# Eight small sums of weights in other places of the VectorE order

## What was changed

The groups of units are numbered anew, so that units 0 and 1 are the first group and units 2 to 4 the second. The sums of units 0 and 1 move from step 10 to steps 6 and 8 and no longer wait for the check of the weights. The sums of units 2 to 4 stay in step 9. Two of the four sums of units 5 to 7 move from behind the first pair into step 10. One operation on the statistics of the last batch moves from step 6 to step 10. The first pair waits for one group instead of two.

```diff
-SUM_UNITS = (slice(2, 5), slice(0, 2), slice(5, 8), slice(8, 10), slice(10, 11), slice(0, 2))
+SUM_UNITS = (slice(0, 2), slice(2, 5), slice(5, 8), slice(8, 10), slice(10, 11), slice(0, 2))
...
-            return SUMS * ((2, 2, 3, 3, 4, 5, 5)[pair_of(n)] if pair_of(n) < 7 else len(SUM_UNITS) if n + 1 >= 3 * NU else 5)
+            return SUMS * ((1, 2, 3, 3, 4, 5, 5)[pair_of(n)] if pair_of(n) < 7 else len(SUM_UNITS) if n + 1 >= 3 * NU else 5)
...
-                dve.wait_ge(w_checked, (9, 9, 10, NU, NU, NU)[g])
+                if g > 0:
+                    dve.wait_ge(w_checked, (9, 10, NU, NU, NU)[g - 1])
...
                     if n == NU:
-                        weight_sums(2)
+                        weight_sums(2, (2, 4))
...
                     row_sums_lo(1, 1)
                     variance2(2)
-                    row_stats2(3, (0,))
+                    weight_sums(0, (1, 3))
                 if n == 8:
                     weights_check(9)
                     hidden_lo(n)
+                    weight_sums(0, (2, 4))
                     weights_check(10)
                 if n == 9:
-                    weight_sums(0, (1, 3))
-                    hidden_lo(n)
-                    weight_sums(0, (2, 4))
-                if n == 10:
-                    shift2(2)
                     weight_sums(1, (1, 3))
                     hidden_lo(n)
                     weight_sums(1, (2, 4))
+                if n == 10:
+                    shift2(2)
+                    weight_sums(2, (1, 3))
+                    hidden_lo(n)
+                    row_stats2(3, (0,))
                     V.reduce_sum(oddp[:, :], odd[:, :], AX.X).then_inc(odd_summed, 1)
```

More of the change, by code:

```diff
@@ L918, in weight_sums @@
                 u = SUM_UNITS[g]
-                home = (W_sums[:, 0:3, :, :], W_sums01_early[:, :, :, :], W_sums[:, 3:6, :, :], W_sums[:, 6:8, :, :],
+                home = (W_sums01_early[:, :, :, :], W_sums[:, 0:3, :, :], W_sums[:, 3:6, :, :], W_sums[:, 6:8, :, :],
                         W_sums01[:, 2:3, :, :], W_sums01[:, 0:2, :, :])[g]
```

## The computation

```python
def _L0_ffn_ref(x, gate_w, up_w, down_w, gate_s, up_s, down_s):
    xf = x.reshape(b * s, h)
    g = jnp.einsum('th,ih->ti', xf, gate_w) * gate_s
    u = jnp.einsum('th,ih->ti', xf, up_w) * up_s
    hdn = jax.nn.silu(g) * u
    out = jnp.einsum('ti,hi->th', hdn, down_w) * down_s
    return out.reshape(b, s, -1)
...
x = x + jnp.tanh(g_xattn[0]) * _L0_xattn_ref(_layernorm(x, axis=-1), ctx_1024, ...)
x = x + jnp.tanh(g_ffn[0]) * _L0_ffn_ref(_layernorm(x, axis=-1), ...)
```

## Where the time went without the edit

| | |
|---|---|
| median of 3 runs | 304.84 us (304.2 to 304.96) |
| the profiled execution, its own time | 304.81 us |
| its span in the trace | 303.1 us |
| TensorE matmuls, busy | 294.0 us, 97% of the span |
| VectorE, busy | 251.7 us, 83% |
| ScalarE, busy | 161.3 us, 53% |
| granted TensorE clock, mean | 0.996 |

### Profiler output for the unedited kernel

The page is one execution under the profiler, slowest core; times in us unless marked ns, Lnnn a source line. Parts: engine busy times, 40 slices in busy tenths (PEclk is TensorE's granted clock), DMA queues, the critical chain, the costliest instruction groups (busy, mean ns, idle before and its releaser), DMA issues.

```text
span 303.1 us, 4818 instructions
## 1 busy us (share of the span) xinstructions
PE 294.0 (97%) x1818; PEld 206.1 (68%) x1818; DVE 251.7 (83%) x421; ACT 161.3 (53%) x246; POOL 78.9 (26%) x65
## 2 busy tenths in 40 slices
PE   7999999999999999999999999999999999999991
PEld 7788888886844444457677777777777777777641
DVE  3879789797868989897998889899797879788764
ACT  4797559977455567573364435555554432345320
POOL 1346524434100001000542504206544300510030
PEclk9999999999999999999999999999999999999998
DMA  7912980491208769100306400303244300030004
GB/s 277 424 64 95 422 352 0 103 233 47 103 10 305 170 155 243 23 0 2 69 1 117 94 2 0 141 0 72 48 91 71 138 2 0 2 138 3 0 1 144
DMA packets 34634, 31.56 MB, mean 104 GB/s; under 512 B 30256, under 2 KB 30512, under 8 KB 33200
## 3 DMA queue, kind: packets, MB, share of 16 engines
q1 hardware_dynamic: 34320, 30.69, 34.1%
q10 hardware_dynamic: 288, 0.52, 0.5%
HBM read 19.67 MB, written 4.19 MB: 79 GB/s over the span
## 4 chain that ended last, share of the span: by engine, by line
PE 76%; DVE 10%; ACT 6%; POOL 2%; issue 2%; DMA 2%; DVEq 0%; POOLq 0%
PE sc L448 29%; PE slot L491 23%; PE sc L440 14%; PE slot L422 7%; DMA xraw<-xT 2%; DVE st L845 1%; PE sc L532 1%; POOL xs L1257 1%; PE slot L377 1%; DVE mixT L866 1%; DVE nmax L832 1%; ACT work L617 1%; ACT xn L643 1%; ACT work L612 1%; ACT xs L630 1%
## 5 line engine op out<-in xcount | busy, mean ns | idle before, releaser
L491 PE MATMUL slot<-W,hid 128*128 128x512 f16 x346 | 94.8, 379 | 0.3 <-DVE xraw L1086 0.3
L448 PE MATMUL sc<-rows,W_sums 128*128 128x256 f16 x448 | 58.7, 273 | 0.0
L743 ACT ACTIVATE hid<-work 128x512 f16<-128x512 f32 x44 | 27.7, 630 | 52.9 <-DVE work L1076 33.6
L448 PEld LDWEIGHTS sc<-rows,W_sums 128*128 128x128 f16 x448 | 43.8, 98 | 17.0
L448 PE MATMUL sc<-rows,W 128*128 128x256 f16 x384 | 49.8, 273 | 0.0
L738 ACT ACTIVATE craw<-craw,usc 128x512 f32<-128x512 f32 x32 | 21.4, 714 | 50.4 <-issue 50.4
L448 PEld LDWEIGHTS sc<-rows,W 128*128 128x128 f16 x384 | 37.6, 98 | 14.6
L491 PEld LDWEIGHTS slot<-W,hid 128*128 128x128 f16 x346 | 33.6, 98 | 17.5 <-DVE xraw L1086 0.8
L422 PE MATMUL slot<-mixT,xs 128*128 128x512 f32 x192 | 45.1, 392 | 0.1
L440 PE MATMUL sc<-rows,W 128*128 128x512 f16 x192 | 43.2, 379 | 0.0
L422 PEld LDWEIGHTS slot<-mixT,xs 128*128 128x128 f32 x192 | 35.7, 188 | 7.5 <-DVE mixT L866 0.3
(11 more groups left out here) (122 smaller groups left out, 405.9 us busy)
## 6 DMA issues: line engine op xcount, KB each, us to landing
wraw<-wu SPq DMA_DIRECT2D x8, 768.0 KB, 4.5
xraw<-xT SPq DMA_DIRECT2D x4, 1024.0 KB, 5.6
X<-x SPq DMA_DIRECT2D x4, 1024.0 KB, 10.1
out<-xraw SPq DMA_DIRECT2D x3, 1024.0 KB, 3.9
up_sum<-wu SPq DMA_DIRECT2D x3, 768.0 KB, 5.3
craw<-ctxT SPq DMA_DIRECT2D x3, 512.0 KB, 5.7
out<-xraw SPq DMA_DIRECT2D x3, 256.0 KB, 2.9
craw<-ctxT ACTq DMA_DIRECT2D x2, 256.0 KB, 3.6
```

The costliest lines, as they stand in the source:

```text
L448: last = MM(sc[:, bank, j * H:(j + 1) * H], weight(n + j, which, k), rows_block((n + j) // NU, ap, slice(blk, blk + 1))[:, 0, :, k, :], st ...
L491: return MM(slot[:, t, :], hid16[:, hp, n % T, t * P:(t + 1) * P], down_weight(n), start=(n % NU == 0 and hp == HI), stop=(stop and hp == LO))
L743: A(hid16[:, HI, n % T, :], hid[:, n % 2, :], ACT.Copy).then_inc(hid_hi, 1)
```

## Measured

About level: a run takes 0.48% less time than it did.

| | before | after |
|---|---|---|
| median of 6 runs | 304.76 us (304.2 to 305.1) | 303.28 us (302.89 to 303.38) |
| ratio after to before | | 0.9952, 95% interval 0.9939 to 0.9965 |
| the profiled execution, its own time | 304.81 us | 303.31 us |
| its span in the trace | 303.1 us | 301.6 us |
| VectorE busy | 251.7 us | 251.5 us |

The kernel is 1.48 us faster. VectorE does the same work as before. Of the 1.48 us, 20.51 - 19.14 = 1.37 us lies between the first product of the first pair and that of the third.

The account below looks back on a forecast made before the run. The prediction took TensorE to bound the kernel where the change acts. Two removed waits, 0.74 + 0.45 = 1.19 us, perhaps 0.1 either way, gave 304.84 - 1.2 = 303.6 us, range 303.1 to 304.3.

Parts of the forecast that it names:

- The first pair waits for sums that it doesn't need to wait for: First pair's third product waits for eight sums but needs four, units 0 and 1; moving them removes the 0.74 us wait.
- How much earlier the sums come: Ahead of the first pair's third product: the change makes the sums of units 0 and 1 ten microseconds sooner.
- The second pair waits for VectorE to empty a bank: One second-pair down loses 0.45 us behind four third-group sums; moving two, about 1.0 us, should remove that wait.
- VectorE pays in steps 6 to 10, at most 0.1 us on TensorE: Two sums entering unit 8 delay the hidden product at 131.88 by 0.2 to 0.3 us: margin or wait about 0.1.
- the feared loss of 2 us: Rival: delayed hidden products make TensorE wait some 0.5 us at every unit 7 to 10; 305.6 us, no separate chance given.
- Nothing behind it takes the gain back: Behind the changed stretch nothing is bound by transfers, so the gain of 1.19 us stays.

## Looking back

### Why the prediction was right, and where it was short

The main cause, as measured: TensorE sets the time, and in the 20.5 us of the first two pairs it waited for VectorE at three places, because VectorE had small operations in the wrong order. With the sums of units 0 and 1 made early, but all four sums of the third group left behind the first pair, the stretch of the first two pairs took 0.71 us less. With two of those four moved ahead of the first pair and all else as before, it took 0.65 us less. With the whole change it took 1.37 us less (20.51 to 19.14), of the 1.48 us by which the medians differ (304.76 to 303.28). The smaller count adds nothing: with the first pair waiting for two groups of sums again and all else as changed, the stretch took the same 19.14 us and the kernel 303.23 us.

**The first pair waits for sums that it doesn't need to wait for: right.** The prediction took 0.74 us from the starts of two rows, not the 0.57 us of idle time that the trace prints, and 0.74 us it was: the third product started 1.17 us after the two down products ahead of it before the change, and 0.43 us after them with it.

**How much earlier the sums come: too high.** The prediction said that the sums of units 0 and 1 come ten microseconds sooner. They are ready at 127.41, against 134.82 before, 7.4 us sooner, because their second half is made in step 8. The error cost nothing, as the product reads them only at 134.56.

**The second pair waits for VectorE to empty a bank: right in the mechanism, too small in the size.** The down products of a batch lie in four banks, which VectorE empties one after the other before those of the next batch may go there. The prediction counted a wait for one bank, the last, 0.45 us. TensorE also waited for the first, 0.19 us, where the trace prints no idle time of the matmuls and their starts show it. This is the step that missed: the term was 0.64 us, not 0.45. When one more operation of 0.60 us was put beside the four sums ahead of that pair, the waits grew to 1.24 us, by the whole of what was added; with two of the four sums gone VectorE began the pair 0.93 us sooner against TensorE, which covered all 0.64.

**VectorE pays in steps 6 to 10, at most 0.1 us on TensorE: right in the outcome, not in the working.** The prediction had 0.2 to 0.3 us left over from the two sums put into step 8, with a margin of about 0.1. Its own figures don't give that: two sums of 0.42 us less a pause of 0.47 us leave 0.37, more than the 0.29 us from the end of the hidden product to TensorE's next use, so a wait of 0.08 us. By the starts the two sums took 0.80 us and the pause took up 0.56 of them. Counted from the first product of the first pair, the hidden product of step 9 came 0.24 us later, that of step 10 only 0.06, because 0.18 us between the starts ahead of it took up the rest. TensorE went through steps 4 to 10 in 32.81 us in both kernels. So the feared loss of 2 us, by a wait at every unit from 7 to 10, didn't occur.

**Nothing behind it takes the gain back: right.** Matched one by one in their order, TensorE's matmuls start 1.05 us earlier than before from the third pair to the last matmul, without a further change. The 1.05 is 1.38 less the 0.33 us by which the first pair began later in this one execution (131.95 against 131.62).

The forecast of 303.6 us (304.84 - 1.19 = 303.65) was 0.37 us above the measured 303.28. The 0.19 us that were missed are half of that. Another 0.08 is that the kernel before came out at 304.76 and not 304.84. The last 0.1 us, between 1.37 and 1.48, is less than the interval of the ratio can tell from nothing (0.9939 to 0.9965, or 1.1 to 1.9 us of gain) and isn't assigned to anything.

### What to carry to other kernels

Where one engine is busy throughout, read its losses from the starts of like pieces of work, not from the idle time that the trace prints: 0.74 us stood there as 0.57, and 0.19 us as nothing. An engine that works in strict order needs its operations sorted by when somebody reads their output; an operation put ahead of a stretch without slack costs its whole length there (0.60 us added, 0.60 us lost), and the same kind of operation ahead of a pause may cost nothing (two sums of 0.80 us delayed VectorE's next work for TensorE by 0.24 us, and TensorE not at all). When a change has two parts that remove two waits, run each alone: here they add up, which one total could not have shown.

### What the runs showed of the hardware

Two executions differ before and behind the stretch of the change by about half of the gain of 1.48 us. In the six profiled executions the first pair began between 131.23 and 131.95 us, with the same program up to step 5. The time from the start of VectorE's last addition to the end of the span, in which the last output lands, was 303.1 - 298.25 = 4.85 us before, 301.6 - 297.20 = 4.40 after, and 302.1 - 298.07 = 4.03 in the run with more work ahead of the second pair. So two spans alone (1.5 us apart here) overstate or understate a change of this size.

On VectorE an operation that reads what the one just before it wrote starts later behind it than one that doesn't. In the changed kernel the first two sums of units 0 and 1, which don't read each other, start 118.05 - 117.71 = 0.34 us apart, and the last two, of which the second waits for the first by a semaphore, 126.98 - 126.53 = 0.45 us, with the same printed duration of 0.42 us. A later group of the kernel before has both in a row: the third of its sums reads the first, made two operations earlier, and starts 165.23 - 164.89 = 0.34 us behind the second; the fourth reads the third and starts 165.68 - 165.23 = 0.45 us behind it.
